# More unread TensorE products in routing, placing, text layers and scan's layernorm, and fewer end waits of the expert blocks

### What is the reference?

```python
# text layer (4 of them): layernorm, state-space mix, layernorm, MLP
def ssm(x, a_diag, Bm, Cm, Dm):
    a = jax.nn.sigmoid(a_diag)
    u = jnp.einsum('btd,ds->bts', x, Bm)
    ...                                   # h = a * h + u_t over t, stacked to H
    return jnp.einsum('bts,sd->btd', H, Cm) + jnp.einsum('btd,de->bte', x, Dm)

# mixture of experts, two groups of 32 experts, two chosen of each
logits = x2 @ router_w
scores = jax.nn.softmax(logits, axis=-1)
expert_weights, expert_indices = lax.top_k(scores, top_k)
flat_e = expert_indices.reshape(-1)
...
order = jnp.argsort(flat_e)
xs = x2[flat_t[order]]
gate = lax.ragged_dot(xs, wg, group_sizes)
up = lax.ragged_dot(xs, wu, group_sizes)
ys = lax.ragged_dot(jax.nn.silu(gate) * up, wd, group_sizes)
ys = ys * flat_w[order][:, None]
return jnp.zeros_like(x2).at[tok].add(ys)
```

### Which lines change?

Unread products are added in several places: before the last spread of layernorms without a source (2, now 6 where two layernorms follow each other), before each inner spread (2), at the end of layernorms that are followed by nothing (4), before the state mix (5), after the logits of the softmax routing (52, now 88), at the end of the sigmoid routing (4), between the row transposes of placing (1 each) and before its one-hot loop (20, now 34), and at TensorE's start in the blocks (24). GpSimd waits for the stores alone at the end of the blocks.

```diff
--- before.py
+++ after.py
@@ -355,14 +355,17 @@
                     if c:
                         keep_warm(nc, m, 7, 1)
                         spread_out(pe, c - 1)
-                keep_warm(nc, m, 7, 2)
+                keep_warm(nc, m, 7, 6 if twice else 2)
                 if gamma or spread_first or not then:
                     spread_out(pe, last)
             if then:
                 products(pe)
             elif twice:
                 for c in range(n_ch):
+                    keep_warm(nc, m, 7, 2)
                     spread_inner(pe, c)
+            if not then and not behind:
+                keep_warm(nc, m, 7, 4)
             if behind:
                 behind[1](pe, normed, *behind_sems)
 
@@ -773,6 +776,7 @@
 
         def mix(pe, normed, input_ready, decay_step, scanned, mixed):
             pe.wait_ge(*landed("state_mix"))
+            keep_warm(nc, m, 7, 5)
             pe.wait_ge(normed, KD * len(halves))
             for k in range(KD):
                 ins = nc.tensor.matmul(m.bank(1, nt, STATE), wB[:, k, :], xn[:, k, :], start=k == 0, stop=k == KD - 1)
@@ -1259,7 +1263,7 @@
             if meanwhile:
                 meanwhile[1](pe, *meanwhile_sems)
             if not sigmoid:
-                keep_warm(nc, m, 4, 52)
+                keep_warm(nc, m, 4, 88)
                 return
             pe.wait_ge(parts_ready, 1)
             for g in range(groups):
@@ -1268,6 +1272,7 @@
                     ins = nc.tensor.transpose(m.ps_bf[:, at:at + ROWT], parts[:, t * groups + g, :],
                                               m.ident_bf[0:ROWT, 0:ROWT])
                 ins.then_inc(turned, 1)
+            keep_warm(nc, m, 0, 4)
 
         @block.scalar
         def _(act):
@@ -1415,10 +1420,11 @@
                     ins = nc.tensor.transpose(m.ps[0:ROWT, (4 + t % 2) * BANK + k * P:(4 + t % 2) * BANK + (k + 1) * P],
                                               m.xn[:, k, t * ROWT:(t + 1) * ROWT], m.ident[:, :])
                 ins.then_inc(rows_turned, 1)
+                keep_warm(nc, m, 6, 1)
             pe.wait_ge(experts_ready, 1)
             nc.tensor.transpose(m.ps[0:1, 7 * BANK:7 * BANK + TABLE], expert_col[0:TABLE, :],
                                 m.ident[0:TABLE, 0:TABLE]).then_inc(experts_turned, 1)
-            keep_warm(nc, m, 6, 20)
+            keep_warm(nc, m, 6, 34)
             for t in range(NROWT):
                 pe.wait_ge(place_ready, t + 1)
                 pe.wait_ge(token_ready, t + 1)
@@ -1622,9 +1628,6 @@
                     gather(*shifted_by(i, r, ROUND))
             last = all_rounds(pool, step, ROUND)
             for r in range(ROUND):
-                pool.wait_ge(gathered[r], last * 16 + 16)
-                pool.wait_ge(weights[r], last * 16 + 16)
-                pool.wait_ge(downs[r], last * 16 + 16)
                 pool.wait_ge(stored[r], last * 16 + 16)
 
         @block.tensor
@@ -1664,6 +1667,7 @@
                 n = value(i, r)
                 if not isinstance(n, int) or n >= 0:
                     down(i, r)
+            keep_warm(nc, m, 7, 24)
             all_rounds(pe, step, 2)
 
         @block.scalar
```

### Where does the old version spend its time?

The page is one execution under the profiler, slowest core; times in us unless marked ns, Lnnn a source line. Parts: engine busy times, 40 slices in busy tenths (PEclk is TensorE's granted clock), DMA queues, the critical chain, the costliest instruction groups (busy, mean ns, idle before and its releaser), DMA issues. The chain is left out here.

```text
span 1589.3 us, 23595 instructions
## 1 busy us (share of the span) xinstructions
PE 1353.4 (85%) x8035; PEld 897.2 (56%) x8035; DVE 816.2 (51%) x1941; ACT 598.4 (38%) x1373; POOL 532.8 (34%) x657
## 2 busy tenths in 40 slices
PE   7988998967888797788836899899899978779998
PEld 4755765533444354777724578666666544446554
DVE  2122123679999857334446559513231459964222
ACT  3353444774657412233321134450342124334233
POOL 1000000249999900455537057100002057730000
PEclk9999998989999997799965899999889979988999
DMA  7111106200000021599932000200000200000000
GB/s 281 37 38 63 53 1 244 114 1 0 1 1 1 0 82 30 170 294 291 290 106 85 27 1 2 90 17 1 0 27 0 106 1 2 2 2 1 1 0 29
DMA packets 54908, 98.98 MB, mean 62 GB/s; under 512 B 11527, under 2 KB 33720, under 8 KB 52384
## 3 DMA queue, kind: packets, MB, share of 16 engines
q1 hardware_dynamic: 38304, 78.21, 14.3%
q0 software_dynamic: 5568, 9.60, 2.3%
q10 hardware_dynamic: 10944, 9.97, 1.8%
HBM read 76.75 MB, written 26.41 MB: 65 GB/s over the span
## 5 line engine op out<-in xcount | busy, mean ns | idle before, releaser
L188 PE MATMUL ps<-pick,ident_bf 128*128 128x512 bf16 x482 | 141.4, 390 | 41.3 <-POOL big L2253 16.7
L1075 PE MATMUL ps<-s,ident 128*128 128x345 f32 (+1 forms) x256 | 96.7, 490 | 17.5 <-POOL s L1171 17.3
L1171 POOL TENSOR_TENSOR s<-s,wa 128x690 f32<-128x690 f32 (+1 forms) x64 | 106.0, 1665 | 16.4 <-DVE s L1207 15.2
L1647 PE MATMUL ps<-big 128*128 128x128 f32 x608 | 85.6, 285 | 25.1 <-DMA big<-in_experts 19.4
L188 PEld LDWEIGHTS ps<-pick,ident_bf 128*128 128x128 bf16 x482 | 45.4, 101 | 91.5 <-issue 26.0
L1647 PEld LDWEIGHTS ps<-big 128*128 128x128 f32 x608 | 75.4, 195 | 34.3 <-issue 17.3
L909 POOL TENSOR_TENSOR xn<-s 128x1104 f32<-128x1104 f32 x2 | 5.0, 2512 | 265.2 <-SPq L94 265.2
L1617 POOL DMA_INDIRECT big<-x_rows,block_idx x76 | 77.8, 1023 | 30.6 <-POOL idle L1616 21.4
L293 PE MATMUL ps<-big,wa 128*128 128x256 f32 (+1 forms) x352 | 86.0, 405 | 0.6 <-ACT s L234 0.6
L1119 ACT ACTIVATE s<-big,small 128x340 f32<-128x340 f32 (+1 forms) x120 | 64.8, 591 | 34.3 <-DVE s L1207 22.7
L293 PEld LDWEIGHTS ps<-big,wa 128*128 128x128 f32 x352 | 66.7, 190 | 18.4 <-issue 0.8
(11 more groups left out here) (354 smaller groups left out, 3163.2 us busy)
## 6 DMA issues: line engine op xcount, KB each, us to landing
big<-in_experts SPq DMA_DIRECT2D x76, 256.0 KB
y_rows<-zeros SPq DMA_DIRECT2D x1, 13824.0 KB, 38.1
big<-in_experts SPq DMA_DIRECT2D x76, 128.0 KB
y_rows<-big ACTq DMA_DIRECT2D x76, 128.0 KB
wa<-in_w SPq DMA_DIRECT2D x8, 1024.0 KB, 4.9
wb<-in_pick SPq DMA_DIRECT2D x1, 2048.0 KB, 13.8
wa<-in_fc_q SPq DMA_DIRECT2D x2, 1024.0 KB, 6.8
wb<-in_mw SPq DMA_DIRECT2D x1, 2048.0 KB, 8.0
```

The lines of the kernel that those rows point to most:

```text
L188: nc.tensor.matmul(m.bank(bank), m.ident_bf[:, :], m.pick[:, 0:BANK], start=True, stop=True)
L1075: ins = nc.tensor.matmul(m.bank(Y, width[g]), m.ident[:, :], seen[s % 3][:, e * width[g]:(e + 1) * width[g]], start=False, stop=i == PAIRS ...
L1171: nc.gpsimd.tensor_tensor(both(seen[s % 3], width[g]), both(state[s % 3], width[g]), c_rows[:, 2 * i:2 * i + 2, 0:width[g]], ALU.mult).the ...
L1647: ins = nc.tensor.matmul(m.ps[:, to:to + P], w[r][:, half * D + k * P:half * D + (k + 1) * P], xt[r][:, k * P:(k + 1) * P], start=k == 0, ...
```

### What were the times without the change?

| what | value |
|---|---|
| time, median of 3 runs | 1595.61 us (1594.17 to 1597.68) |
| profiled execution, time | 1591.12 us |
| profiled execution, span | 1589.3 us |
| mean granted TensorE clock | 0.929 |
| PE busy | 1353.4 us (85%) |
| PEld busy | 897.2 us (56%) |
| DVE busy | 816.2 us (51%) |
| ACT busy | 598.4 us (38%) |
| POOL busy | 532.8 us (34%) |
| unread products (L188), 482 of them | 141.4 us, mean 390 ns |

### What happened to the run time?

Run time went down by 1.4%.

The changed kernel took 1572.23 us (median of 4 executions, 1566.27 to 1575.73), the kernel before 1594.89 us beside it (1591.44 to 1597.68). The ratio is 0.9855, 95% interval 0.9815 to 0.9895: faster, by 22.7 us of medians. The profiled execution took 1569.53 us with a span of 1567.7 us, so the two spans differ by 21.6 us. The mean granted clock rose from 0.929 to 0.951, and PE's busy time fell from 1353.4 to 1346.1 us although more products were issued: what was already there ran faster.

The account below looks back on a forecast made before the run. In most touched stretches only TensorE, at the low clock, holds up the other engines. Terms of -7, -4, +0.8, +1, -2.5, -4, -1, -1 and 0 us were taken as about -15 us: 1581 us, within 1573 to 1591.

Parts of the forecast that it names:

- +0.8: Scan's layernorm: cost in us of the four unread products now ahead of the last spread, taken off the -4 us saving.
- Last stage: The kernel's last stage: forecast to save 1 us, given without any working.
- Placing's loop: One-hot loop of placing, 12 tiles in 20.20 us at clock 0.51: full clock gives -6.5 us, 4 counted.
- The full price: Placing's one-hot loop: -6.5 us if it runs at full clock, VectorE needing about 1.15 us a tile.
- the doubt: Placing's one-hot loop may not hold full clock, having run 20 us without the clock rising; only 4 us counted.
- Blocks: Start of the blocks: 24 products take 5.2 us in a 5.52 us gap, then start at full clock, -1 us.
- Text layers: State mix at full clock, about 5.3 us instead of about 7.1: 1.8 us saved in each of four layers, -7.
- Scan's layernorm and products: Scan's layernorm: inner spreads, mean products and first scan products at full clock give -4 us, less 0.8 for added products.
- Routing: Routing stage: 88 products take 19.3 us, end about 1.3 us after VectorE and hold the barrier, +1 us.
- Sums and ranks: The four sums and rank products behind routing, 5.1 us at half clock before: forecast -2.5 us.
- End waits: Waits taken out at the blocks' end had come true before the last store: 0 us.

Follow-up runs that it names:

- 20 products ahead: The changed kernel with 20 unread products ahead of placing's one-hot loop instead of 34: 1579.31 us, ratio to the kernel before 0.992.

### Why was the prediction right in its direction and too small in its size?

The forecast was 1581 us, 1573 to 1591, by unread products that close TensorE's pauses and so keep its clock. The measured 1572.23 us lies 0.8 us below that range, and the saving of 22.7 us is half as much again as the 15 us forecast. The mechanism was right; what failed is the sizing. Its terms were added up wrongly (they make -17.7 us and not -15), the last stage was put at -1 us without a row behind it and measured -5.1 us, and the blocks were put at -1 us and measured -3.0 us.

The main cause of the saving is the one named: in the changed kernel's trace the stretches of the mix, scan's layernorm, the sums and the one-hot loop, which had run at a granted clock of 0.5 to 0.83, run at 1.00, and products taken back alone brought the low clock back in the last mixture, in the sums, in the loop and in two of the four mixes. The largest single piece in that trace is the one-hot loop of placing: 20.20 us at half clock before, 13.45 us at full clock after, and 20.20 us again in the trace of a kernel with 20 instead of 34 products ahead of it (kernel time 1579.31 us).

- **The sum itself.** The terms as they were written (-7, -4, +0.8, +1, -2.5, -4, -1, -1) add up to -17.7 us, and the text said "about -15". With the true sum the forecast would have been about 1578 us.
- **The total is in part the luck of four executions.** Six more of the same kernel took 1577.74 us beside 1594.03 us of the kernel before, 16.3 us less, and over all ten the median is 1576.3 us, inside the stated range. The sizes below are those of one trace, of an execution of 1569.53 us.
- **Last stage, forecast -1 us: measured -5.1 us.** This is the worst-sized term. The forecast gave it no row and no working. In the trace before, its 48 logit products took 6.41 us and in the trace after 4.06 us; with the four products at each of its two stage changes taken out, they took 6.50 us and the whole stretch to the end 4.96 us more than in the changed kernel. The helper that got the four products at its end serves the last mixture as well as the first, so this stage had to be costed like the others.
- **Placing's loop, forecast -6.5 us of which 4 counted: -6.75 us in the trace.** The full price was right, the doubt was right too, but of the wrong kind. The loop does not fall each time or never: two kernels that differ from the changed one only in other stages (no products ahead of the mix, none in the last mixture) had it at 19.62 and 19.17 us, two traces of the changed kernel at 13.45 and 13.44 us. Its ten executions fall into three of 1566 to 1570 us and seven of 1575 to 1580 us; with one more unread product in each tile all five lay from 1565.75 to 1571.22 us. That the slower group of the changed kernel is the loop at half clock is inferred from this and from what such a loop costs: up to the blocks' first transpose 26.64 and 28.07 us against 19.24 us, and up to the first gather of the combination 190.05 and 191.55 us against 183.71 us. No trace shows it in that kernel itself, and the kernel before spreads as widely (1587.74 to 1598.61 us in nine executions). The 20.20 us with 20 products ahead stand in a single trace too; what sets it apart is that the loop was low there from its start, after a pause of 4.40 us, and not some 2 to 3 us in, after 1.38 us. If the slower group is the loop, most executions of the changed kernel do without this largest piece, and the four behind 1572.23 us held two of each group.
- **Why one program can have either speed.** The Trainium skill, page "TensorE: Matmul & The Clock Gate", section "What's actually happening", says that the activity monitor's view of the engine is not tied to the kernel's start, so that the same kernel changes clock at other places from run to run. The traces agree as far as they go: the loop with the same instructions ran at 1.00 throughout in the changed kernel, and fell after some 3 us in the kernel that differs from it only in the last mixture. The Trainium skill, same page, section "A second HAM failure mode: psum-queue depth-cycling", has a kernel whose frequent short pauses sent the clock back and forth. Here the loop, whose weight loads pause 0.15 us a tile, fell in two traces of such kernels and stayed at 0.50 to its end; it held 1.00 in two traces of the changed kernel with the same pauses, and in the one trace with a product more in each tile.
- **Blocks, forecast -1 us: -3.0 us.** The 24 products filled the wait for the first gather (they ran from 629.91 us to about 635.0 us, the first transpose began at 634.88 us) and the blocks started at a clock of 1.00, where they had started at 0.50. From the loop's end to the first gather of the combination it is 173.22 us before and 170.26 us after, and 169.0 to 171.9 us in all seven traces with these products. No kernel was run without them alone, so that they made the 3.0 us is argued and not shown. With the loop's 6.75 us the stretch up to the combination lost 9.71 us where 5 were forecast.
- **Text layers, forecast -7 us: -4.16 us in this trace.** The mix got its 1.6 us in each layer (7.11 to 5.49 us), near the 1.8 forecast. The forecast read these records as twelve products; they are twelve records of six float32 products, which leaves its times as they are. But in two of the four layers the clock then fell one stage later, and the means there took 3.50 and 3.28 us instead of 1.97. The forecast left out that the pause of a stage change (1.03 us) stands right behind. Other traces with the same products had this fall in none of the four layers, and the text part at 221.0 to 222.0 us, 5.8 to 6.8 us less than before and close to the forecast. With the five products ahead of the mix taken out, two of the four mixes were at 7.11 us again and the text part took 226.93 us.
- **Scan's layernorm and products, forecast -3.2 us: -3.9 us. Routing, +1 us: +1.5 us. Sums and ranks, -2.5 us: -2.6 us.** These came out near their size, the first two somewhat larger: with 52 instead of 88 products in routing, routing was 1.53 us shorter and the sums behind it 2.82 us longer.
- **End waits, forecast 0: 0.01 us.**
- Stages that the change leaves alone gave 3.2 us back in that one trace; 2.2 us of it was absent from a second trace; the cause of the other 1.1 us stays open.

### What carries over to other kernels?

Cost unread products stage by stage with the granted clock of each stretch, and look at every place that a shared helper puts them, the last stage included: here that stage gave 5 us for two times four products of 0.21 us each. What counts is the pause they close and what comes behind it; the price of the products is only what outlasts the slowest engine of the stage (1.5 us in routing). Where work is paced by another engine and leaves TensorE short pauses, full clock in one trace need not be full clock in every execution: repeat the timing until the spread is known, and try the unread work inside the loop, not only ahead of it.

### What did the runs show of the hardware?

- The one-hot loop was seen at two lasting speeds. Once it had fallen to half clock it did not recover before its end, with PE busy all the time (14.00 of 14.00 us at 0.50 in one of them), in four traces: the kernel before, and the changed kernel with 20 products ahead of the loop, without the mix's products, and without the last mixture's. Yet at the blocks' start the clock came back under the unread products: in the kernel without the last mixture's products, 24 of them begun at 0.50 took 7.02 us, less than twice the 5.12 us of the changed kernel, and the first four transpose records behind them took 0.60 us where the kernel before took 0.69 us for two. Why the clock came back there and not in the loop stays open.
- A pause of 1.38 us ahead of the loop went with either speed, one of 3.70 us (the kernel before) and one of 4.40 us with the low one from the start, and none (13.24 us for the loop) to the full one in the single trace of it.
- In the text layers with the five products, the same instructions had the fall behind the mix in two of the four layers in two traces (3.3 to 3.5 us for the means) and in none in four traces (1.97 us).
